# Four parameter vectors spread by TensorE from one 2 KB row, GpSimd's bias add taken forward, and eleven more products of zeros before the graph stage

## The chip, the cores and the metric

One Trainium2 chip, all 8 cores, one program on each. The work is split by graphs: each core has 8 of the 64 graphs and nothing is exchanged. The metric is the device time in microseconds of the slowest core. About 1% is what a measurement of this kernel can tell from no change.

## The reference, cut to what matters

```python
# x: (64, 128, 128) float32; adj: (64, 128, 128) int32 with values 0 and 1; R = 4 relations
x = x + gnn(layernorm(x), adj, weight, bias)   # masks = (adj == r+1), h = masks @ x, y = sum_r h_r @ weight_r + bias
x = x + ffn(layernorm(x), ln_w, ln_b, W, b)    # 30 steps of the line below

def step(h):
    h = h + 0.01 * tanh(h)
    h = h * sigmoid(h)
    h = layernorm(h) * ln_w + ln_b
    return h @ W.T + b
```

The four vectors of this case are the graph stage's `bias`, then `ln_w`, `ln_b` and `b`, each of 128 numbers.

## The kernel before, in words

Everything of a core's 8 graphs stays in SBUF. Graphs are handled in pairs, "duos" (four of them, j = 0 to 3), and two duos make a "wave". The program has three stages.

Loading. SyncE's queue issues x in three pieces (duo 0, duo 1, duos 2 and 3), then the graph weights `gw_sb`, then the four vectors as one broadcast to all 128 partitions (`rows`, 128 copies of 2 KB, 256 KB in all), then `fw_sb`. ScalarE's queue issues the adjacency in the same three pieces and then loads its table.

Prologue: the graph stage and the first layer norms. VectorE takes statistics of x (`statistics`, L397), finds the reciprocal root by three short operations (`root_step`, L415, L422, L426), and lays the four masks of a wave (`masks`, L465) between them. The masks of wave 0 need both casts of the adjacency, which ScalarE makes (L329). `high` (L452) and `low` (L459) write the normed x in two float16 parts. TensorE begins with eleven products of zeros (`warm_up`, L610), which compute nothing that is used. Then `gather` (L592) multiplies a part by the four masks of a graph, one product of 512 columns; a graph has two such products, so four graphs of a wave have eight. ScalarE copies the result out of PSUM (`copy_h`, L343), `weigh` (L604) multiplies by the four weights, and VectorE's `add_gnn` (L495) adds y to `xg`, which is x plus the bias. GpSimd writes `xg` (`with_bias`, L285) and scales `fw_sb` by `ln_w` and `ln_b` (L293, L294); ahead of these it casts the second half of the adjacency (L282). TensorE's order in the prologue is: 8 gathers of wave 0, three weighs, 2 gathers of graphs 4 and 5, the fourth weigh, 6 gathers, two weighs, two transposes of the weights, two weighs.

Loop. 30 steps over all four duos; nothing of the change lies in it.

Each engine runs its own list of instructions in the order in which it is written, and waits on semaphores by name. What stands behind a waiting instruction on its engine waits too. A float32 product shows as two records on TensorE in the profile, a float16 product as one.

The change touches the lists of all five engines ahead of the loop. On SyncE's queue the broadcast of `rows` goes (L251). On ScalarE a load of 2 KB comes ahead of the three adjacency loads and a copy ahead of the casts. On TensorE the product with ones, and further products of zeros, come ahead of the first gather. On GpSimd the order of L282 to L294 is changed. VectorE gets one memset.

Of the kernel before, what the change touches and what calls it, by code (L numbers as in the profile page):

```python
# [33 lines left out]
P = 128  # L34
# [5 lines left out]
DUOS = GRAPHS // DUO  # L40
WAVES = 2
PER_WAVE = DUOS // WAVES
# [47 lines left out]


WARM_AT_START = 11
WARM_BEFORE_STEPS = 10


# [3 lines left out]
SUM_BY_DVE = (1, 2)  # L99
SUM_BY_PE = (0, 3)  # L100

N_WEIGHT_DMAS = 2
H_BANKS = 4


def build(nc, x, adj_t, gw, vectors, fw, out):
    ctx = ExitStack()
    with ctx:
        def sb(name, shape, dt=FP32):
            return ctx.enter_context(nc.sbuf_tensor(name, shape, dt))  # L110

        def sem(name):
            return ctx.enter_context(nc.semaphore(name))

        def sems(name, n):
            return [sem(f"{name}{i}") for i in range(n)]


        ident = sb("ident", [P, P])
        gw_sb = sb("gw_sb", [P, R, P])  # L120
        rows = sb("rows", [P, 4, P])
        gb_row, lnw_row, lnb_row, fb_row = (rows[:, k] for k in range(4))
        fw_sb = sb("fw_sb", [P, P])
# [13 lines left out]
        adj_in = sb("adj_in", [P, DUOS, DUO, P], I32)  # L137
        adj_b = sb("adj_b", [P, DUOS, DUO, P], F16)
# [24 lines left out]
        def blocks(t):  # L163

            return t.rearrange("p (g k) -> p g k", k=BLOCK)
# [7 lines left out]
        h_ps = [ps[:, 2 + i, :] for i in range(H_BANKS)]  # L173
# [15 lines left out]

        wt_ps = ps[:, 2, 0:P]  # L190
        bt_ps = ps[:, 3, 0:P]
        warm_ps = ps[:, 3, 0:P]


        x_loaded = sems("x_loaded", 3)
        adj_loaded = sems("adj_loaded", 3)
        weights_loaded = sem("weights_loaded")
        gw_loaded = sem("gw_loaded")
        zeros_ready = sem("zeros_ready")
        zeroed = sem("zeroed")  # L200
        scan_ready = sem("scan_ready")
        ident_ready = sem("ident_ready")
        adj_cast = sems("adj_cast", 3)
# [33 lines left out]
        def load(engine, tile, source, duos, loaded):  # L237
            a, b = duos
            piece = source[:, a * DUO:b * DUO, :].rearrange("p (j g) c -> p j g c", g=DUO)
            engine.dma_start(tile[:, a:b], piece).then_inc(loaded, 16)  # L240
# [4 lines left out]
        @block.sync  # L245
        def _(sp):
            load(sp, x_in, x, (0, 1), x_loaded[0])
            load(sp, x_in, x, (1, 2), x_loaded[1])
            load(sp, x_in, x, (2, 4), x_loaded[2])
            sp.dma_start(gw_sb[:], gw).then_inc(gw_loaded, 16)  # L250
            sp.dma_start(rows[:], vectors.rearrange("(a k) c -> a k c", a=1).to_broadcast([P, 4, P])).then_inc(  # L251
                weights_loaded, 16)
            sp.dma_start(fw_sb[:], fw).then_inc(weights_loaded, 16)
            for w in range(WAVES):
                for j in range(w * PER_WAVE, (w + 1) * PER_WAVE):
                    sp.wait_ge(o_ready[j], 1)
                for g in BY_ACT:
                    if g // WAVE == w:
                        sp.wait_ge(biased[g], STEPS)
                sp.dma_start(out[:, w * WAVE:(w + 1) * WAVE, :].rearrange("p (j g) c -> p j g c", g=DUO),  # L260
                             o_sb[:, w * PER_WAVE:(w + 1) * PER_WAVE]).then_inc(stored, 16)
            sp.wait_ge(stored, 16 * WAVES)


        @block.gpsimd
        def _(pool):
            nc.gpsimd.memset(ident[:], 0.0).then_inc(zeroed, 1)
            nc.gpsimd.memset(factors[:], 0.0).then_inc(zeroed, 1)
            nc.gpsimd.memset(coefs[:], 0.0).then_inc(zeroed, 1)
            pool.wait_ge(zeroed, 3)  # L270
            nc.gpsimd.affine_select(out=ident[:], in_=ident[:], compare_op=ALU.not_equal, fill=1.0, base=0,
                                    pattern=[[-1, P]], channel_multiplier=1).then_inc(ident_ready, 1)

            for w in range(WAVES):
                nc.gpsimd.memset(blocks(factors[:, w])[:, :, ONE_AT], 1.0)
            for i, factor in enumerate(ROOT_FACTORS):
                for k, c in enumerate(IN_POWERS):
                    last = nc.gpsimd.memset(blocks(coefs[:, i])[:, :, 3 * k], c * factor * math.sqrt(P))
            last.then_inc(scan_ready, 1)

            pool.wait_ge(adj_loaded[2], 16)
            nc.gpsimd.tensor_copy(adj_b[:, PER_WAVE:], adj_in[:, PER_WAVE:]).then_inc(adj_cast[2], 1)  # L282

            def with_bias(j):
                nc.gpsimd.tensor_tensor(xg[:, j], x_in[:, j], gb_row.unsqueeze(1).to_broadcast([P, DUO, P]),  # L285
                                        ALU.add).then_inc(xg_ready[j], 1)

            pool.wait_ge(weights_loaded, 16 * N_WEIGHT_DMAS)
            for loaded in x_loaded:
                pool.wait_ge(loaded, 16)  # L290
            for j in range(PER_WAVE):
                with_bias(j)
            nc.gpsimd.tensor_tensor(fw_w[:], fw_sb[:], lnw_row, ALU.mult).then_inc(fw_scaled, 1)  # L293
            nc.gpsimd.tensor_tensor(fw_b[:], fw_sb[:], lnb_row, ALU.mult).then_inc(fw_scaled, 1)  # L294
            for j in range(PER_WAVE, DUOS):
                with_bias(j)

            pool.wait_ge(b_raw_ready, 1)
            for j in range(DUOS):
                pool.wait_ge(x1_ready[j], 1)  # L300
                nc.gpsimd.tensor_tensor(x1b[:, j], x1[:, j], b_raw[:].unsqueeze(1).to_broadcast([P, DUO, P]),
                                        ALU.add).then_inc(x1b_ready[j], 1)

            def add_bias(i, g):
                j, e = divmod(g, DUO)
                final = i == STEPS - 1
                pool.wait_ge(scaled[g], i + 1)
                nc.gpsimd.tensor_tensor((o_sb if final else H)[:, j, e], V[:, j, e],  # L308
                                        x1b[:, j, e] if final else b_row[:], ALU.add).then_inc(biased[g], 1)

            pool.wait_ge(b_row_ready, 1)
            for i in range(STEPS):
                for g in BY_ACT:
                    add_bias(i, g)
# [2 lines left out]
        @block.scalar  # L317
        def _(act):

            load(act, adj_in, adj_t, (0, 1), adj_loaded[0])  # L320
            load(act, adj_in, adj_t, (1, 2), adj_loaded[1])
            load(act, adj_in, adj_t, (2, 4), adj_loaded[2])
            act.wait_ge(ident_ready, 1)
            nc.scalar.activation(warm[:], ident[:, 0:1], ACT.Silu)


            for j in range(PER_WAVE):
# [62 lines left out]
        def _(dve):  # L390
            stt, tt, ts = nc.vector.scalar_tensor_tensor, nc.vector.tensor_tensor, nc.vector.tensor_scalar

            nc.vector.memset(zeros[:], 0.0).then_inc(zeros_ready, 1)

            def statistics(j, src):

                nc.vector.bn_stats(st[:, j], src[:, j].rearrange("p g c -> p c g")).then_inc(  # L397
                    stats_ready[j // PER_WAVE], 1)
# [184 lines left out]
        def _(pe):  # L583
            def gather(g, c):

                j, e = divmod(g, DUO)
                pe.wait_ge((hi_ready, lo_ready)[c][j], 1)
                if c == 0:
                    pe.wait_ge(mask_ready[j // PER_WAVE], R)
                    if g >= H_BANKS:  # L590
                        pe.wait_ge(h_copied, g - H_BANKS + 1)
                done = nc.tensor.matmul(h_ps[g % H_BANKS], part[:, c, j, e], mask[:, g].rearrange("p r n -> p (r n)"),  # L592
                                        start=(c == 0), stop=(c == PARTS - 1))
                if c == PARTS - 1:
                    done.then_inc(h_summed, 1)
# [12 lines left out]
            def warm_up(n):  # L608
                for _ in range(n):
                    nc.tensor.matmul(warm_ps, zeros[:], zeros[:], start=True, stop=True)  # L610

            pe.wait_ge(zeros_ready, 1)
            warm_up(WARM_AT_START)


            for j in (0, 1):
                for c in range(PARTS):
                    for e in range(DUO):
                        gather(j * DUO + e, c)
            for g in (0, 1, 2):  # L620
                weigh(g)
            gather(4, 0)
            gather(5, 0)
            weigh(3)
            gather(4, 1)
# [17 lines left out]
            def h_plus_tanh(i, j):  # L643
# [5 lines left out]
                if i == 0 and j == 0:  # L649
                    warm_up(WARM_BEFORE_STEPS)  # L650
                pe.wait_ge(tanh_ready[j], i + 1)
# [56 lines left out]
```

## Time and profile before

| | us |
|---|---|
| median of the 3 runs shown (lowest, highest) | 172.93 (172.67, 174.46) |
| the profiled execution, its own time | 171.13 |
| its span, first to last instruction of its slowest core (core 2) | 169.3 |
| spans of the other cores | 166.5 to 169.0 |
| PE, DVE, ACT, POOL busy (core 2) | 161.3, 153.8, 140.2, 37.2 |

The span leaves out 1.83 us of the profiled execution's own time. PE is TensorE, DVE is VectorE, ACT is ScalarE, POOL is GpSimd, SP is SyncE; a name with a q is the engine's own queue of DMA issues. Times within a trace are counted from the span's start on that core. Busy shares of the whole span say little here, since the loop takes most of it.

### The profile page before, as it was taken

To read this page: it belongs to the slowest core of one execution; us is meant where nothing else is said; L and a number is where in the kernel's file an instruction comes from. 1 tells how busy PE (TensorE), PEld (TensorE's weight loads), DVE (VectorE), ACT (ScalarE), POOL (GpSimd) and SP (SyncE) were. 2 spreads that over 40 slices of the span, in tenths; PEclk is the share of its full clock that TensorE was granted. 3 is DMA by queue.
4 is the path that set the end of the run, shared out by engine and by line. 5 is a ranking of instruction groups with operands and counts; after the bars stand their busy time and mean duration, and the time that the engine had idled before them with its cause. 6 is when DMAs were issued, how large, how long until landed. Compare 5 with 4: busy or idle time off the path is not lost.

```text
span 169.3 us, 3736 instructions; the slowest of 8 cores (166.5 to 169.3 us)
## 1 busy us (share of the span) xinstructions
PE 161.3 (95%) x1084; PEld 139.9 (83%) x1084; DVE 153.8 (91%) x601; ACT 140.2 (83%) x441; POOL 37.2 (22%) x101
## 2 busy tenths in 40 slices
PE   7469999999999999999999999999999999999992
PEld 7329897878888988888888888888888888988882
DVE  1399879999999999999999999999999999999993
ACT  4066518989999999999999999999999999999991
POOL 4074060122222221112222222111222222221112
PEclk9999999999999999999999999999999999999999
DMA  5910000000000000000000000000000000000003
GB/s 100 252 36 0 6 0 0 2 2 4 0 2 0 4 0 0 2 6 0 0 0 4 2 2 0 0 4 0 0 2 4 2 0 0 0 6 0 0 0 124
DMA packets 1603, 2.38 MB, mean 14 GB/s; under 512 B 176, under 2 KB 816, under 8 KB 1584
## 3 DMA queue, kind: packets, MB, share of 16 engines
q1 hardware_dynamic: 1152, 1.64, 3.8%
q10 hardware_dynamic: 432, 0.52, 1.1%
q8 instruction: 8, 0.13, 0.3%
q14 instruction: 11, 0.09, 0.2%
HBM read 1.64 MB, written 0.52 MB: 13 GB/s over the span
## 4 chain that ended last, share of the span: by engine, by line
DVE 46%; ACT 29%; issue 11%; PE 8%; DMA 3%; ACTq 0%; DVEq 0%; SPq 0%
DVE st L397 26%; ACT T L362 19%; DVE root L426 9%; ACT V L379 5%; ACT G L367 5%; PE ps L604 4%; DVE factors L415 4%; DMA x_in<-in_x 3%; PE ps L592 3%; DVE factors L422 3%; DVE H L556 2%; DVE H L505 1%; DVE part L452 1%; DVE o_sb L556 1%; ACTq L378 0%
## 5 line engine op out<-in xcount | busy, mean ns | idle before, releaser
L663 PE MATMUL ps<-w_eff,g_t 128*128 128x128 f32 x480 | 64.4, 287 | 0.0
L663 PEld LDWEIGHTS ps<-w_eff,g_t 128*128 128x128 f32 x480 | 59.0, 190 | 1.9
L556 DVE SCALAR_TENSOR_TENSOR H<-ps,root,b_row 128x128 f32<-128x128 f32 x174 | 50.3, 345 | 0.8
L308 POOL TENSOR_TENSOR H<-V,b_row 128x128 f32<-128x128 f32 x58 | 26.4, 455 | 111.1 <-ACT V L379 111.0
L397 DVE BATCH_NORM_STATS2 st<-G 128x6 f32<-128x256 f32 x120 | 45.3, 423 | 4.2 <-ACT G L367 0.3
L362 ACT ACTIVATE T<-H 128x256 f32<-128x256 f32 x120 | 43.2, 408 | 4.1 <-DVE H L505 3.5
L652 PE MATMUL ps<-T,ident 128*128 128x256 f32 x120 | 37.6, 395 | 0.0
L648 PE MATMUL ps<-H,ident 128*128 128x256 f32 x120 | 35.9, 381 | 0.1
L371 ACT COPY g_t<-ps 128x256 f32<-128x256 f32 x120 | 35.9, 396 | 0.0
L657 PE MATMUL ps<-ident,G 128*128 128x128 f32 x240 | 32.3, 277 | 0.0
L657 PEld LDWEIGHTS ps<-ident,G 128*128 128x128 f32 x240 | 27.6, 140 | 4.7
L379 ACT ACTIVATE V<-ps,root 128x128 f32<-128x128 f32 x60 | 22.0, 367 | 10.3 <-DVE root L426 8.8
L652 PEld LDWEIGHTS ps<-T,ident 128*128 128x128 f32 x120 | 20.2, 189 | 7.6 <-ACT T L362 6.2
L540 DVE TENSOR_TENSOR U<-H,T 128x256 f32<-128x256 f32 x60 | 22.6, 417 | 0.1
L367 ACT ACTIVATE G<-ps 128x256 f32<-128x256 f32 x60 | 22.4, 374 | 0.0
L648 PEld LDWEIGHTS ps<-H,ident 128*128 128x128 f32 x120 | 18.5, 190 | 4.0 <-DVE H L505 0.5
L367 ACT ACTIVATE G<-U 128x256 f32<-128x256 f32 x60 | 21.3, 404 | 0.0
L426 DVE TENSOR_TENSOR_SCAN root<-factors,coefs 128x64 f32<-128x64 f32 x64 | 18.5, 290 | 0.0
L415 DVE TENSOR_SCALAR factors<-st 128x16 f32<-128x16 f32 x64 | 11.6, 181 | 0.2
L422 DVE TENSOR_SCALAR factors<-factors 128x40 int32<-128x40 int32 x64 | 10.8, 168 | 0.0
L592 PE MATMUL ps<-mask,part 128*128 128x512 f16 x16 | 5.6, 502 | 3.7 <-DVE mask L465 3.7
L604 PEld LDWEIGHTS ps<-gw_sb,h_sb 128*128 128x128 f32 x64 | 8.2, 201 | 0.7 <-issue 0.3
(46 smaller groups left out, 65.2 us busy)
## 6 DMA issues: line engine op xcount, KB each, us to landing
out<-o_sb SPq DMA_DIRECT2D x2, 256.0 KB, 2.2
adj_in<-in_adj ACTq DMA_DIRECT2D x2, 128.0 KB, 4.4
x_in<-in_x SPq DMA_DIRECT2D x2, 128.0 KB, 4.2
x_in<-in_x SPq DMA_DIRECT2D x1, 256.0 KB, 6.7
adj_in<-in_adj ACTq DMA_DIRECT2D x1, 256.0 KB, 6.8
gw_sb<-in_L_gnn_weight SPq DMA_DIRECT2D x1, 256.0 KB, 6.8
rows<-in_vectors SPq DMA_DIRECT2D x1, 256.0 KB, 6.9
fw_sb<-in_L_ffn_W SPq DMA_DIRECT2D x1, 64.0 KB, 6.8
```

Of the source, the lines that this page charges most:

```text
L308: nc.gpsimd.tensor_tensor((o_sb if final else H)[:, j, e], V[:, j, e], x1b[:, j, e] if final else b_row[:], ALU.add).then_inc(biased[g], 1)
L362: nc.scalar.activation(T[:, j], H[:, j], ACT.Tanh, scale=1.0 / HSCALE).then_inc(tanh_ready[j], 1)
L367: nc.scalar.activation(G[:, j], source, ACT.Silu, scale=1.0 / HSCALE).then_inc(silu_ready[j], 1)
L371: nc.scalar.copy(g_t[:, j], gt_ps[j]).then_inc(gt_ready[j], 1)
L379: nc.scalar.activation(V[:, j, e], result_ps(g), ACT.Copy, scale=root_of(g)).then_inc(scaled[g], 1)
L397: nc.vector.bn_stats(st[:, j], src[:, j].rearrange("p g c -> p c g")).then_inc(stats_ready[j // PER_WAVE], 1)
L426: nc.vector.tensor_tensor_scan(root[:, w], factors[:, w], coefs[:, factor_of(n)], 0.0, ALU.mult, ALU.add).then_inc(root_op[w], 1)
L556: done = stt(out=(o_sb if final else H)[:, j, e], in0=result_ps(g), scalar=root_of(g), in1=x1b[:, j, e] if final else b_row[:], op0=ALU.mu ...
L648: nc.tensor.matmul(u_ps[j], ident[:], H[:, j], start=True, stop=False)
L652: nc.tensor.matmul(u_ps[j], ident[:], T[:, j], start=False, stop=True).then_inc(sum_ready[j], 1)
L657: last = nc.tensor.transpose(gt_ps[j][:, e], G[:, j, e], ident[:])
L663: nc.tensor.matmul(result_ps(g), g_t[:, j, e], w_eff[:], start=True, stop=True).then_inc(product_ready[g], 1)
```

## The change

The vectors come as one row of 512 numbers into one partition, on ScalarE's queue, ahead of the adjacency. TensorE multiplies a row of 128 ones by it, which gives 128 equal rows in PSUM (bank 4, which the third graph's gather uses later and so waits for `rows_ready`). ScalarE copies them to `rows`. GpSimd adds the bias to duos 0 and 1 as soon as `rows` and that piece of x are there, then casts the adjacency, then adds the bias to duos 2 and 3, then scales the weights. The eleven products of zeros at the start become five, the product with ones, and three; eleven more follow once the second piece of the adjacency has landed.

```diff
+WARM_AFTER_LOAD = 11
@@ sync
             sp.dma_start(gw_sb[:], gw).then_inc(gw_loaded, 16)
-            sp.dma_start(rows[:], vectors.rearrange("(a k) c -> a k c", a=1).to_broadcast([P, 4, P])).then_inc(
-                weights_loaded, 16)
             sp.dma_start(fw_sb[:], fw).then_inc(weights_loaded, 16)
@@ gpsimd
+            pool.wait_ge(rows_ready, 1)
+            with_bias(0)
+            with_bias(1)
             pool.wait_ge(adj_loaded[2], 16)
             nc.gpsimd.tensor_copy(adj_b[:, PER_WAVE:], adj_in[:, PER_WAVE:]).then_inc(adj_cast[2], 1)
-            pool.wait_ge(weights_loaded, 16 * N_WEIGHT_DMAS)
-            for loaded in x_loaded:
-                pool.wait_ge(loaded, 16)
-            for j in range(PER_WAVE):
-                with_bias(j)
+            with_bias(2)
+            with_bias(3)
+            pool.wait_ge(weights_loaded, 16)
             nc.gpsimd.tensor_tensor(fw_w[:], fw_sb[:], lnw_row, ALU.mult).then_inc(fw_scaled, 1)
             nc.gpsimd.tensor_tensor(fw_b[:], fw_sb[:], lnb_row, ALU.mult).then_inc(fw_scaled, 1)
-            for j in range(PER_WAVE, DUOS):
-                with_bias(j)
@@ scalar
+            act.dma_start(vectors_in[:], vectors.rearrange("(a k) c -> a (k c)", a=1)).then_inc(vectors_loaded, 16)
             load(act, adj_in, adj_t, (0, 1), adj_loaded[0])
...
             nc.scalar.activation(warm[:], ident[:, 0:1], ACT.Silu)
+            act.wait_ge(rows_spread, 1)
+            nc.scalar.copy(rows[:].rearrange("p k c -> p (k c)"), rows_ps).then_inc(rows_ready, 1)
@@ vector
             nc.vector.memset(zeros[:], 0.0).then_inc(zeros_ready, 1)
+            nc.vector.memset(one_row[:], 1.0).then_inc(one_row_ready, 1)
@@ tensor
             pe.wait_ge(zeros_ready, 1)
-            warm_up(WARM_AT_START)
+            warm_up(WARM_AT_START // 2)
+            pe.wait_ge(vectors_loaded, 16)
+            pe.wait_ge(one_row_ready, 1)
+            nc.tensor.matmul(rows_ps, one_row[:], vectors_in[:], start=True, stop=True).then_inc(rows_spread, 1)
+            warm_up(WARM_AT_START // 3)
+
+            pe.wait_ge(adj_loaded[1], 16)
+            warm_up(WARM_AFTER_LOAD)
```

`with_bias(j)` now waits for the piece of x that holds duo j (`x_loaded[min(j, 2)]`); the gather of graph 2 waits for `rows_ready`.

GpSimd's list before, from the cast of the adjacency (`adj_b`) to the first instruction that waits for the prologue's end; `xg` is x plus the bias, `fw_w` and `fw_b` the scaled weights:

```order
L282 CAST adj_b<-adj_in 128x512 [waits adj_loaded2]
L285 TENSOR_TENSOR xg<-x_in,rows 128x256 [waits x_loaded1,x_loaded2,x_loaded0,weights_loaded]
L285 TENSOR_TENSOR xg<-x_in,rows 128x256
L293 TENSOR_TENSOR fw_w<-fw_sb,rows 128x128
L294 TENSOR_TENSOR fw_b<-fw_sb,rows 128x128
L285 TENSOR_TENSOR xg<-x_in,rows 128x256 x2
```

And the same stretch of GpSimd's list now:

```order
L288 TENSOR_TENSOR xg<-x_in,rows 128x256 [waits x_loaded0,rows_ready]
L288 TENSOR_TENSOR xg<-x_in,rows 128x256 [waits x_loaded1]
L295 CAST adj_b<-adj_in 128x512 [waits adj_loaded2]
L288 TENSOR_TENSOR xg<-x_in,rows 128x256 [waits x_loaded2] x2
L299 TENSOR_TENSOR fw_w<-fw_sb,rows 128x128 [waits weights_loaded]
L300 TENSOR_TENSOR fw_b<-fw_sb,rows 128x128
```

The same seven instructions stand there; two of the adds have moved ahead of the cast, and only the scaling of the weights still waits for the last load.

TensorE's list before, from its start to the first weigh (`part` and `mask` are a gather's operands, `gw_sb` and `h_sb` a weigh's):

```order
L610 MATMUL ps<-zeros 128x128 [waits zeros_ready]
L610 MATMUL ps<-zeros 128x128 x10
L592 MATMUL ps<-mask,part 128x512 [waits mask_ready0,hi_ready0] x2
L592 MATMUL ps<-mask,part 128x512 [waits lo_ready0] x2
L592 MATMUL ps<-mask,part 128x512 [waits mask_ready0,hi_ready1] x2
L592 MATMUL ps<-mask,part 128x512 [waits lo_ready1] x2
```

And TensorE's list now, over the same stretch:

```order
L620 MATMUL ps<-zeros 128x128 [waits zeros_ready]
L620 MATMUL ps<-zeros 128x128 x4
L626 MATMUL ps<-vectors_in,one_row 128x512 [waits one_row_ready,vectors_loaded]
L620 MATMUL ps<-zeros 128x128 x3
L620 MATMUL ps<-zeros 128x128 [waits adj_loaded1]
L620 MATMUL ps<-zeros 128x128 x10
L602 MATMUL ps<-mask,part 128x512 [waits mask_ready0,hi_ready0] x2
L602 MATMUL ps<-mask,part 128x512 [waits lo_ready0] x2
L602 MATMUL ps<-mask,part 128x512 [waits rows_ready,mask_ready0,hi_ready1]
L602 MATMUL ps<-mask,part 128x512 [waits mask_ready0,hi_ready1]
L602 MATMUL ps<-mask,part 128x512 [waits lo_ready1] x2
```

The gathers keep their order; ahead of them the eleven products of zeros have become nineteen, with two waits for loads and the product with ones between them.

## Rows read from the trace of the kernel before

**Rows 1.** The cores: span, mean granted clock of TensorE

```profile
core 2: 169.3 us, clock 1.000
...
core 4: 166.5 us, clock 1.000
```

**Rows 2.** The chain that ended last, core 2, prologue: start us, us, what

```profile
1.18 5.66 DMA x_in<-in_x
...
22.92 0.43 DVE x L495
```

**Rows 3.** The timeline of VectorE, core 4: start us, us, instruction, idle before

```profile
20.00 0.42 DVE L495 TENSOR_TENSOR x<-ps,xg 128x256 f32<-128x256 f32 x1 [0.24 <-PE ps L604]
```

**Rows 4.** The timeline of TensorE, core 2

```profile
1.06 5.06 PE L610 MATMUL ps<-zeros 128*128 128x128 f32 x22 [1.06 <-DVE zeros L393]
9.84 3.57 PE L592 MATMUL ps<-mask,part 128*128 128x512 f16 x8 [3.72 <-DVE mask L465]
13.21 3.20 PE L604 MATMUL ps<-gw_sb,h_sb 128*128 128x128 f32 x24
16.25 0.59 PE L592 MATMUL ps<-mask,part 128*128 128x512 f16 x2
...
22.65 0.60 PE L648 MATMUL ps<-H,ident 128*128 128x256 f32 x2
23.09 2.39 PE L610 MATMUL ps<-zeros 128*128 128x128 f32 x20
```

**Rows 5.** The timeline of TensorE, core 3

```profile
7.50 0.59 PE L592 MATMUL ps<-mask,part 128*128 128x512 f16 x2 [1.39 <-DVE mask L465]
8.25 1.47 PE L592 MATMUL ps<-mask,part 128*128 128x512 f16 x6 [0.16 <-DVE part L459]
9.56 2.84 PE L604 MATMUL ps<-gw_sb,h_sb 128*128 128x128 f32 x24
```

**Rows 6.** The timeline of TensorE, core 5

```profile
8.47 3.79 PE L592 MATMUL ps<-mask,part 128*128 128x512 f16 x8 [3.20 <-DVE mask L465]
12.05 4.00 PE L604 MATMUL ps<-gw_sb,h_sb 128*128 128x128 f32 x24
```

**Rows 7.** Stretches of core 5: length, PE PEld DVE ACT POOL busy, granted clock, DMA share, GB/s

```profile
8.50:12.00 3.50, 3.46 (x8) 1.23 (x9) 3.46 (x10) 2.01 (x6) 3.00 (x6) 0.50 0.02 5
```

**Rows 8.** The timeline of ScalarE, core 2

```profile
0.74 1.38 ACTq L240 DMA_DIRECT2D adj_in<-in_adj  x3
...
7.04 0.41 ACT L329 CAST adj_b<-adj_in 128x256 f16<-128x256 int32 x1 [3.00 <-DMA adj_in<-in_adj]
...
11.31 1.08 ACT L343 ACTIVATE h_sb<-ps 128x512 f32<-128x512 f32 x2 [1.04 <-PE ps L592]
```

**Rows 9.** The timeline of ScalarE, core 5

```profile
6.06 0.41 ACT L329 CAST adj_b<-adj_in 128x256 f16<-128x256 int32 x1 [1.96 <-DMA adj_in<-in_adj]
```

**Rows 10.** The timeline of VectorE, core 2, first wave and the start of the second

```profile
7.33 0.18 DVE L415 TENSOR_SCALAR factors<-st 128x16 f32<-128x16 f32 x1
7.55 0.29 DVE L465 TENSOR_SCALAR mask<-adj_b 128x512 f16<-128x512 f16 x1
...
8.51 0.98 DVE L452 TENSOR_SCALAR part<-x_in,st,root 128x128 f16<-128x128 f32 x2
...
9.62 0.59 DVE L452 TENSOR_SCALAR part<-x_in,st,root 128x128 f16<-128x128 f32 x2
...
11.58 0.60 DVE L415 TENSOR_SCALAR factors<-st 128x16 f32<-128x16 f32 x1
```

**Rows 11.** The timeline of GpSimd, core 2

```profile
8.55 0.61 POOL L282 CAST adj_b<-adj_in 128x512 f16<-128x512 int32 x1 [5.99 <-DMA adj_in<-in_adj]
9.95 2.19 POOL L285 TENSOR_TENSOR xg<-x_in,rows 128x256 f32<-128x256 f32 x2 [0.80 <-DMA fw_sb<-in_L_ffn_W]
```

**Rows 12.** The page's DMA issues: KB each, median us from issue to landing

```profile
x_in<-in_x SPq DMA_DIRECT2D x2, 128.0 KB, 4.2
...
rows<-in_vectors SPq DMA_DIRECT2D x1, 256.0 KB, 6.9
```

More of the change, by code:

```diff
@@ L100 @@
 SUM_BY_PE = (0, 3)
-N_WEIGHT_DMAS = 2
 H_BANKS = 4
@@ L120, in build @@
         gw_sb = sb("gw_sb", [P, R, P])
+        vectors_in = sb("vectors_in", [1, 4 * P])
+        one_row = sb("one_row", [1, P])
         rows = sb("rows", [P, 4, P])
@@ L191, in build @@
         bt_ps = ps[:, 3, 0:P]
+        rows_ps = h_ps[2]
         warm_ps = ps[:, 3, 0:P]
@@ L200, in build @@
         zeroed = sem("zeroed")
+        vectors_loaded = sem("vectors_loaded")
+        one_row_ready = sem("one_row_ready")
+        rows_spread = sem("rows_spread")
+        rows_ready = sem("rows_ready")
         scan_ready = sem("scan_ready")
@@ L279, in _, with with_bias @@
             last.then_inc(scan_ready, 1)
+            def with_bias(j):
+                pool.wait_ge(x_loaded[min(j, 2)], 16)
+                nc.gpsimd.tensor_tensor(xg[:, j], x_in[:, j], gb_row.unsqueeze(1).to_broadcast([P, DUO, P]),
+                                        ALU.add).then_inc(xg_ready[j], 1)
+            pool.wait_ge(rows_ready, 1)
+            with_bias(0)
+            with_bias(1)
             pool.wait_ge(adj_loaded[2], 16)
             nc.gpsimd.tensor_copy(adj_b[:, PER_WAVE:], adj_in[:, PER_WAVE:]).then_inc(adj_cast[2], 1)
-            def with_bias(j):
-                nc.gpsimd.tensor_tensor(xg[:, j], x_in[:, j], gb_row.unsqueeze(1).to_broadcast([P, DUO, P]),
-                                        ALU.add).then_inc(xg_ready[j], 1)
-            pool.wait_ge(weights_loaded, 16 * N_WEIGHT_DMAS)
-            for loaded in x_loaded:
-                pool.wait_ge(loaded, 16)
-            for j in range(PER_WAVE):
-                with_bias(j)
+            with_bias(2)
+            with_bias(3)
+            pool.wait_ge(weights_loaded, 16)
             nc.gpsimd.tensor_tensor(fw_w[:], fw_sb[:], lnw_row, ALU.mult).then_inc(fw_scaled, 1)
             nc.gpsimd.tensor_tensor(fw_b[:], fw_sb[:], lnb_row, ALU.mult).then_inc(fw_scaled, 1)
-            for j in range(PER_WAVE, DUOS):
-                with_bias(j)
             pool.wait_ge(b_raw_ready, 1)
@@ L589, in gather @@
                     pe.wait_ge(mask_ready[j // PER_WAVE], R)
+                    if g == 2:
+                        pe.wait_ge(rows_ready, 1)
                     if g >= H_BANKS:
```

## The prediction, as it was put on record

> **What bounds the kernel now.** I read the cores first, then the chain of waits, then the timelines engine by engine. The cores differ: core 2 needs 169.3 us, core 4 166.5 us [rows 1]. The chain shows where: in the prologue it runs from the landing of the second piece of x, 5.66 us after its issue, to `add_gnn(3)` on VectorE (L495) at 22.92 us [rows 2]. On core 4 the same instruction starts at 20.00 us [rows 3]. 169.3 - 22.92 = 146.4 and 166.5 - 20.00 = 146.5: behind this marker all is alike. The span is the marker plus 146.4, and the change can only work ahead of the marker.
>
> From the first gather at G to the marker TensorE is the bound on the slow cores, and its rate decides. On core 2 the first eight gathers follow each other until the weighs begin: 13.21 - 9.84 = 3.37 us; the weighs take until 16.25, 3.04 us; from there to the marker are 6.67 us [rows 2, 4]. On core 3 the same gathers, with two waits for VectorE's `low` among them, need 9.56 - 7.50 = 2.06 us and the weighs 2.84 us, of which 0.16 us is the overlap that core 2 shows too (13.21 + 3.20 - 16.25), so 2.68 us [rows 4, 5]. On core 5 they need 12.05 - 8.47 = 3.58 us and 4.00 - 0.16 = 3.84 us [rows 6], and there the page gives the granted clock of the stretch as 0.50, the lower level, 1.2 GHz [rows 7]. Core 2's eight gathers take 3.57 us where core 5's take 3.79, so I read its clock from the durations as low too, although its mean is given as 1.000 [rows 1, 4, 6]. What went before: TensorE had been idle 3.72 us on core 2, 3.20 us on core 5, 1.39 us on core 3 [rows 4 to 6]. The products of zeros say the same: 22 records in 5.06 us at the start, 20 in 2.39 us later, while TensorE is kept busy [rows 4].
>
> So a warm start gives marker = G + 2.06 + 2.68 + 6.67 = G + 11.4, and the low clock costs core 2 (3.37 - 2.06) + (3.04 - 2.68) = 1.67 us and core 5 (3.58 - 2.06) + (3.84 - 2.68) = 2.68 us. Core 5's marker is 12.05 + 4.00 - 0.16 + 6.67 = 22.56 us, only 0.36 us before core 2's, though its adjacency came 0.98 us earlier (casts at 6.06 and 7.04 us) [rows 6, 8, 9].
>
> **The products of zeros.** Eleven at the high clock take 11 x 0.24 = 2.6 us (a product is two records), at the low one 5.06 us [rows 4]. They start when the second piece of the adjacency lands, about 7.0 us on core 2, after the other three have ended. At the high clock they end at 9.6 us, ahead of the gather at 9.84: they cost nothing and the idle time of 3.72 us is gone. I take this, as TensorE has then worked since 1.06 us nearly without a break. What remains idle ahead of the gather is below core 3's 1.39 us, which the clock outlived. The worth is -1.67 us on core 2, -2.68 on core 5. At the low clock they would end at 12.1 us: a rival below.
>
> **The row of vectors.** Its landing is not in the trace. The fastest load of x (the mean of two is 4.2, the other took 5.66) landed 2.7 us after issue; the broadcast that it replaces took 6.9 us [rows 2, 12]. I take 2.7, as it is issued first: 0.74 + 2.7 = 3.4 us. Five products of zeros end at 1.06 + 5 x 0.46 = 3.4 us too. The product with ones has 512 columns; one of 256 starts 0.44 us ahead of the next (22.65 and 23.09) [rows 4], so 0.9 us at the high clock and 1.8 us at the low. I take 1.8: core 2 is at low pace until the zeros end at 6.1 us [rows 4]. Ready at 5.2 us; ScalarE's copy is half of 1.08 us [rows 8], 5.8 us. Behind it on ScalarE wait the two casts, 0.41 us each [rows 8], so the second can end no earlier than 6.6 us. On core 2 it ends at 7.45 anyway [rows 8]: nothing lost. On core 5 it ended at 6.47 [rows 9]: 0.13 us. A core whose loads came earlier loses more, but has it to spare. The adjacency is issued one DMA later, 1.38 / 3 = 0.46 us [rows 8]; between none and all of this may show in its landing.
>
> The memset of ones on VectorE stands ahead of its wait for x and costs nothing. Without the broadcast 256 KB less come in, so the last load, for which GpSimd waited 0.80 us, comes earlier [rows 11]; the weights' scaling is not late today and gains nothing.
>
> **GpSimd's adds.** Today they start at 9.95 us, in the second wave [rows 11]. Now duo 0 is added from 5.8 us and duo 1 from 6.9 us, at 1.1 us each (2.19 / 2) at most, just where VectorE does the first roots and masks on the way to G. Beside GpSimd VectorE's instructions are held: the two of L452 at 8.51, beside the cast that starts at 8.55, took 0.98 us where the next two took 0.59; L415 took 0.60 us beside the adds and 0.18 at 7.33 with GpSimd idle [rows 10, 11]. A hold is 0.4 us by both. I count one for duo 1's add, +0.42 us on G, and half of another (0.21) for duo 2's add, which may now follow the cast at 9.2 us while `low` is still due. What this takes from the second wave (L415's 0.42 us and the like) gains nothing, since TensorE is the bound there. The bounds are none and three whole operations, 0 to 2.8 us (1.1 + 1.1 + 0.61).
>
> The Trainium skill, "SBUF — State Buffer", section "SBUF: two separate sides", speaks against this part: VectorE, in some modes or with two SBUF inputs, and GpSimd take one port pair in turn, for a whole instruction, and the loser stands still. The 0.42 us agree in kind, and by the rule a hold could last as long as the add itself. The sum would then have 1.1 us in place of 0.42; that is the fourth case below.
>
> **The sum.** If all lands as in this execution, core 2 has -1.67 + 0.42 = -1.25, marker 21.67, and core 5 -2.68 + 0.13 + 0.42 = -2.13, marker 20.43. Which core is last depends on the slowest landing of eight, which is not fixed: one core had 7.04, another 6.06. I take the middle, 21.05, and add the half hold: marker 21.3, 1.6 us earlier than 22.92. Span 167.7, and with the 1.83 us outside it 169.5 in place of 171.13. The median of the runs is 1.80 above the profiled execution; I carry the difference over: 172.93 - 1.6 = 171.3 us. Its own range is -0.8 (late landing, a hold and a half) to -2.1, 170.8 to 172.1.
>
> **The rivals.**
>
> Loads early on all cores. Without the broadcast x and the adjacency could land on every core as on core 4. For it: 256 KB less. Against it: the broadcast was issued behind them. Then the row's chain sets the casts, 6.6 us; the first mask follows 0.1 later, as on core 2 (7.45 to 7.55), and G 9.84 - 7.55 - 0.42 (the hold already in it) + 0.42 = 2.29 us on: G 9.0, marker 20.4, -2.5: 170.4 us. If the product with ones also ran at the high clock, -3.4: 169.5.
>
> The zeros in the way. If TensorE is still, or again, at low pace when the adjacency lands, eleven products hold the first gather until 12.1 us. The eight gathers then run without a wait, 0.3 us quicker than core 3's: 12.1 + 11.4 - 0.3 = 23.2, +0.3 on core 2. If the clock rises half-way, 22.0: -0.9. For it: core 2 kept low pace through 5.06 us of zeros. About 172.6.
>
> The row late: the slower end. ScalarE takes its list in order, so the casts, which today need nothing but their loads, wait for the row, its product and its copy. If the row lands like the broadcast, 6.9 us after issue, at 7.6, the product ends at 9.4, the copy at 10.0, the casts at 10.8, and G is 13.2, +3.4 us against -1.67: 174.6 us. It decides from the point where G is 9.84 + 1.67 = 11.5, that is a row that lands after about 5.9 us, 5.2 after its issue. Against it: it is first in its queue and 2 KB long.
>
> The holds eat it. Two holds of 1.1 us in place of 0.42 and 0.21 turn core 2's -1.67 into +0.5: 173.4; one of them leaves -0.6: 172.3. This is what the change would be if only the order of GpSimd mattered.
>
> **How the numbers follow.** The forecast has 0.50, early loads 0.20, zeros in the way 0.13, holds 0.10, the row late 0.07. About 1% (1.7 us) is what a measurement here can tell from no change, so the border is at 171.2, and the forecast's own range lies over it: 0.24 of its 0.50 below. With early loads 0.20 and 0.01 of the others, faster is 0.45. The row late gives 0.06 and the holds 0.02: slower 0.08. The rest, 0.47, is within 1%. The range runs from the lower end of early loads, 169.4, to 173.2, which takes in the zeros and most of the holds and leaves the late row out.
>
> **What would show it.** Right: the first eight gathers start at 9 to 10.5 us on the slowest core and take about 2.1 us until the weighs, the products of zeros end before them, the casts start after 5.8 us, and the marker lies at 20.4 to 22.1 us with 146.4 us behind it. Wrong: gathers of 0.43 us each on a late core, zeros that end after the masks, casts that begin after 7.5 us with the adjacency long there, VectorE's L415, L422 or L452 at 1 us or more beside GpSimd, or a loop of another length.

## The result, and the profile after

The changed kernel takes 173.02 us (median of 20 runs, 172.0 to 173.5), the kernel before 172.62 us (20 runs, 170.31 to 174.46). The ratio is 1.0061, 95% interval 1.0039 to 1.0083: slower by 0.6%, within the 1% of "no change", where 171.3 us and a gain of 1.6 us had been forecast. The ratio is not the quotient of the two medians, because it leaves out the executions of the kernel before that ran in a slower state, in which the cores of a die show a lower clock. The profiled execution took 172.8 us with these spans (before: [rows 1]):

```profile
core 2: 170.8 us, clock 0.997
...
core 4: 170.0 us, clock 1.000
```

All eight cores now need 170.0 to 170.8 us: the quick ones have lost most. The timeline of TensorE on core 2 answers [rows 4]:

```profile
1.05 2.50 PE L620 MATMUL ps<-zeros 128*128 128x128 f32 x10 [1.05 <-DVE zeros L400]
3.49 2.07 PE L626 MATMUL ps<-vectors_in,one_row 1*128 1x512 f32 x2
5.49 1.65 PE L620 MATMUL ps<-zeros 128*128 128x128 f32 x6
8.00 5.06 PE L620 MATMUL ps<-zeros 128*128 128x128 f32 x22 [0.86 <-DMA adj_in<-in_adj]
12.85 1.94 PE L602 MATMUL ps<-mask,part 128*128 128x512 f16 x8
14.63 2.84 PE L614 MATMUL ps<-gw_sb,h_sb 128*128 128x128 f32 x24
```

The first gather starts at 12.85 us instead of 9.84, behind a block of zeros that ran at low pace to its end. The gathers then run at the high clock: 14.63 - 12.85 = 1.78 us in place of 3.37. As in the prediction, the clock of core 2 is read here from durations; the granted clock is given as 1.00 for both stretches. ScalarE on core 2 answers [rows 8]:

```profile
5.59 0.58 ACT L331 COPY rows<-ps 128x512 f32<-128x512 f32 x1 [1.47 <-PE ps L626]
6.08 0.41 ACT L336 CAST adj_b<-adj_in 128x256 f16<-128x256 int32 x1
7.97 0.41 ACT L336 CAST adj_b<-adj_in 128x256 f16<-128x256 int32 x1 [1.49 <-DMA adj_in<-in_adj]
```

The row is copied by 6.2 us (5.8 forecast), and the second cast still waits 1.49 us for its load. That cast starts at 7.28 to 8.05 us on all cores. VectorE on core 2 answers [rows 10], then GpSimd answers [rows 11]:

```profile
8.48 0.29 DVE L473 TENSOR_SCALAR mask<-adj_b 128x512 f16<-128x512 f16 x1 [2.67 <-ACT adj_b L336]
...
9.80 0.68 DVE L452 SCALAR_TENSOR_TENSOR mean_r<-st,root 128x4 f32<-128x4 f32 x1
10.41 1.24 DVE L460 TENSOR_SCALAR part<-x_in,st,root 128x128 f16<-128x128 f32 x2
11.57 0.56 DVE L473 TENSOR_SCALAR mask<-adj_b 128x512 f16<-128x512 f16 x1
12.05 0.59 DVE L460 TENSOR_SCALAR part<-x_in,st,root 128x128 f16<-128x128 f32 x2
...
23.98 0.42 DVE L503 TENSOR_TENSOR x<-ps,xg 128x256 f32<-128x256 f32 x1 [0.64 <-PE ps L614]
```

```profile
6.26 1.40 POOL L288 TENSOR_TENSOR xg<-x_in,rows 128x256 f32<-128x256 f32 x2 [3.70 <-ACT rows L331]
9.12 0.61 POOL L295 CAST adj_b<-adj_in 128x512 f16<-128x512 int32 x1 [1.46 <-DMA adj_in<-in_adj]
9.69 1.46 POOL L288 TENSOR_TENSOR xg<-x_in,rows 128x256 f32<-128x256 f32 x2
11.11 0.46 POOL L299 TENSOR_TENSOR fw_w<-fw_sb,rows 128x128 f32<-128x128 f32 x1
11.52 0.46 POOL L300 TENSOR_TENSOR fw_b<-fw_sb,rows 128x128 f32<-128x128 f32 x1
```

From the first mask to the end of the last of wave 0 VectorE needs 12.13 - 8.48 = 3.65 us; before it was 2.14 (7.55 to the 9.69 where the last mask ended). GpSimd is busy beside it from 9.12 to 11.98 us: the pair of L460 takes 1.24 us, and 0.59 once GpSimd is done.

The account on core 2, in terms of the marker (the start of the last `add_gnn`): first mask 0.93 us later (8.48 - 7.55), masks 1.51 us longer, the zeros 0.57 us past them (12.85 - 12.13, where 0.15 was usual), together G, the start of the first gather, comes 3.01 us later; from G to the marker it is 11.13 instead of 13.08 us, -1.95. The marker moves from 22.92 to 23.98, +1.06. The span grew by 1.5: the missing 0.4 us lie in the loop, told last.

The DMA issues of core 2 show the trade (KB, median us to landing). Before, x's two small pieces took 4.2 us [rows 12] and the adjacency's two as in the first line here; the other two lines are after:

```profile
adj_in<-in_adj ACTq DMA_DIRECT2D x2, 128.0 KB, 4.4
...
x_in<-in_x SPq DMA_DIRECT2D x2, 128.0 KB, 3.2
adj_in<-in_adj ACTq DMA_DIRECT2D x2, 128.0 KB, 5.2
```

### The profile page after: what moved, and what is told of

It reads as the page before. It is cut to its first block, busy times and chain, and to the rows that moved or that the text cites. A ratio compares the mean times of both kernels' runs of the same rounds, so it can differ in the third digit from the quotient of the medians.

```text
span 170.8 us, 3774 instructions; the slowest of 8 cores (170.0 to 170.8 us)
## 1 busy us (share of the span) xinstructions
PE 165.7 (97%) x1102; PEld 143.0 (84%) x1102; DVE 153.8 (90%) x602; ACT 140.6 (82%) x442; POOL 36.2 (21%) x101
## 2 busy tenths in 40 slices
DMA packets 1462, 2.14 MB, mean 13 GB/s; under 512 B 161, under 2 KB 801, under 8 KB 1442
## 4 chain that ended last, share of the span: by engine, by line
DVE 43%; ACT 31%; issue 11%; PE 9%; DMA 4%; ACTq 1%; DVEq 0%
DVE st L405 25%; ACT T L369 20%; DVE root L434 9%; ACT G L374 5%; ACT V L386 5%; PE ps L614 4%; DVE factors L423 4%; DMA adj_in<-in_adj 4%; PE ps L620 3%; DVE factors L430 3%; PE ps L602 2%; DVE H L564 2%; DVE H L513 1%; ACT g_t L378 1%; DVE o_sb L564 1%
## 5 line engine op out<-in xcount | busy, mean ns | idle before, releaser
L548 DVE TENSOR_TENSOR U<-H,T 128x256 f32<-128x256 f32 x60 | 22.7, 418 | 0.1
L620 PEld LDWEIGHTS ps<-zeros 128*128 128x128 f32 x58 | 10.7, 282 | 3.8 <-issue 1.5
L620 PE MATMUL ps<-zeros 128*128 128x128 f32 x58 | 11.6, 379 | 1.9 <-DVE zeros L400 1.1
L423 DVE TENSOR_SCALAR factors<-st 128x16 f32<-128x16 f32 x64 | 11.2, 175 | 0.2
```

## The experiments

Ratios are to the kernel before on the same chip, with 95% intervals. "Slowest" is the slowest core of the profiled execution.

**b1, the load alone.** The kernel before with only the extra load.

```diff
+act.dma_start(vectors_in[:], ...)   # ahead of the adjacency; not used
```

> The kernel before, with nothing added but the 2 KB load of the row ahead of the three adjacency loads on ScalarE's queue (the row is not used, the broadcast stays). Theory 1, the order of the loads: the second piece of the adjacency lands with the later group, ScalarE's second cast starts at 7.3 to 8.1 us on most cores (4.2 to 7.0 before, 7.3 to 8.1 with the whole change), and the time is 0.3 to 1.5 us longer than before. Rival, the missing broadcast or chance moved it: the second cast stays at 4.2 to 7.0 us on most cores and the time is within 0.3 us of before.

Measured: 1.0157 (1.0095 to 1.0219). The second cast starts at 7.04 to 8.69 us on all eight cores (4.24 to 7.04 before), with the broadcast still there. On core 6:

```profile
5.14 0.40 ACT L333 CAST adj_b<-adj_in 128x256 f16<-128x256 int32 x1 [1.01 <-DMA adj_in<-in_adj]
8.69 0.40 ACT L333 CAST adj_b<-adj_in 128x256 f16<-128x256 int32 x1 [3.15 <-DMA adj_in<-in_adj]
```

With 2 KB in front the earliest of the eight second casts starts 2.8 us later and the latest 1.65 us later, and the kernel is slower by more than with the whole change.

**e1, no block of zeros; e2, GpSimd late; e3, both eased.**

```diff
-pe.wait_ge(adj_loaded[1], 16); warm_up(WARM_AFTER_LOAD)      # e1
+pool.wait_ge(lo_ready[1], 1)   # e2, e3: cast first, then this wait, then the four adds
-WARM_AFTER_LOAD = 11
+WARM_AFTER_LOAD = 5            # e3 alone
```

> The change without its eleven products of zeros behind the load. Theory 2, two costs side by side: the masks of wave 0 end at 11.5 to 12.2 us whether the zeros are there or not, so the gathers start there, 0 to 0.9 us earlier than with zeros, but at the low clock: the first eight take 3.3 to 3.6 us instead of 1.8 to 2.1 and the weighs up to 3.9, the marker lies at 24.3 to 25.5 us and the time is 0.5 to 1.7 us longer than with the whole change (some 1.0 to 2.2% over before with it). Rival, the zeros alone cost: the gathers start up to 0.9 us earlier at the high clock, the marker lies at 22.9 to 23.2 us and the time is 0.5 to 0.9 us shorter than with the whole change.

> The change with GpSimd's adds moved behind VectorE's first wave (the cast first, then a wait for the low part of duo 1, then the four adds and the scaling). Theory 2: VectorE's masks of wave 0 end at 10.0 to 10.7 us instead of 11.7 to 12.1, but TensorE is in the eleven products of zeros until 11.8 to 12.9 us, so the first gather, the marker (23.1 to 24.0 us) and the time stay within 0.4 us of the whole change. Rival, the holds alone cost: the first gather starts at 10.1 to 10.8 us and the time is 1.2 to 1.8 us shorter than with the whole change. If the masks' end does not move, VectorE was not held by GpSimd.

> As the run with GpSimd's adds behind the first wave, with five products of zeros behind the load instead of eleven. Theory 2: the five end at 9.6 to 10.4 us at the low clock, about when the masks end (10.0 to 10.7 us); the gathers start at 10.1 to 10.8 us, and if the clock has risen by then the marker lies at 21.5 to 22.3 us and the time is 1.2 to 2.0 us shorter than with the whole change, 0.3 to 1.2 us shorter than before; if it has not, the gathers take 3.4 us and the time is as with the whole change. Rival, neither holds nor zeros cost anything: the marker stays at 23.1 to 24.0 us though both ends moved.

Measured: e1 1.0134 (1.008 to 1.0188): the gathers start with the masks (10.4 to 11.6 us) but at the low pace on every core, markers 23.7 to 24.9 us against 23.1 to 24.0 in the change. The zeros earn more than they cost. e2 1.005 (1.0022 to 1.0078), as the change: the masks end at 10.05 to 11.18 us, about 1 us earlier than in the change, and the zeros hold the gather. On core 0 the last mask ended at 10.05:

```profile
7.37 5.03 PE L619 MATMUL ps<-zeros 128*128 128x128 f32 x22 [0.23 <-DMA adj_in<-in_adj]
12.22 1.90 PE L601 MATMUL ps<-mask,part 128*128 128x512 f16 x8
```

So the zeros and the holds lie side by side in time, and easing the holds alone shows nothing in the time. e3 1.003 (0.9997 to 1.0063) missed the 1.2 us or more that had been expected of it: the gathers start at 10.0 to 11.3 us, but on cores 0, 1 and 6 they take 3.40 to 3.57 us at low pace, and on core 7, at the high clock, TensorE then waits 1.13 us for VectorE's second wave, beside which the adds now run:

```profile
12.42 2.84 PE L613 MATMUL ps<-gw_sb,h_sb 128*128 128x128 f32 x24
16.39 0.60 PE L601 MATMUL ps<-mask,part 128*128 128x512 f16 x2 [1.13 <-DVE part L459]
```

**e4, e5, v2: the row elsewhere.** Behind the adjacency, its copy behind the casts (e4); on GpSimd's own queue (e5); there too, with the copy between the casts, the paced zeros of b2 below and the adds for duos 2 and 3 behind the first wave (v2).

```diff
-act.dma_start(vectors_in[:], ...)            # from the head of ScalarE's queue
+act.dma_start(vectors_in[:], ...)            # e4: behind its third load
+nc.gpsimd.dma_start(vectors_in[:], ...)      # e5, v2: ahead of GpSimd's memsets
```

> The change with the row's load issued behind the three adjacency loads on ScalarE's queue, and its copy behind the two casts. Theory 1, the order of the loads: the second cast starts at 4.2 to 7.0 us again, as before, and the masks of wave 0 end earlier than with the whole change; the row lands at 4 to 7 us, and its product and the zeros behind it end no earlier than about 11.5 to 13 us where the row is late, so part of that is lost to TensorE's own order: marker 22.0 to 23.8 us, time 0 to 1.2 us shorter than with the whole change. Rival, the missing broadcast moved the adjacency: the second cast stays at 7.3 to 8.1 us.

> The change with the row's load issued by GpSimd's own queue, ahead of its memsets, instead of ScalarE's. Theory 1: with ScalarE's queue free the second cast starts at 4.2 to 7.3 us again (but no earlier than 6.5, behind the copy of the row), the masks of wave 0 end at 8.5 to 10.9 us, and the eleven products of zeros, which start at 7.1 us or with the landing, hold the first gather until 10.5 to 12.3 us: slowest core's marker 22.0 to 23.4 us, time 0.3 to 1.4 us shorter than with the whole change. Rival, any load in front delays the adjacency: the second cast stays at 7.3 to 8.1 us and the time is as with the whole change.

> All three put right: the row's load on GpSimd's queue, its copy between the two casts, the paced products of zeros, and GpSimd's adds for duos 2 and 3 behind VectorE's first wave (those for 0 and 1 as the row lands). By the theories: second cast at 4.5 to 7.3 us, masks end 6.8 to 9.6 us, first gather within 0.4 us of it at the high clock, slowest core's marker 20.4 to 21.7 us, time 1.2 to 2.4 us shorter than before. If the time is not shorter than that of the kernel before with paced zeros alone, the row brings nothing of its own.

Measured: 1.0289 (1.0244 to 1.0335), 1.0188 (1.0147 to 1.0228), 1.0143 (1.0103 to 1.0183): all worse. In e4 the second cast is back at 4.7 to 7.5 us, so the order of loads moved it, not the missing broadcast. But a row that isn't first is itself late, and TensorE's list waits for it; core 5 of e4:

```profile
5.70 0.41 ACT L334 CAST adj_b<-adj_in 128x256 f16<-128x256 int32 x1 [1.15 <-DMA adj_in<-in_adj]
10.21 0.59 ACT L336 COPY rows<-ps 128x512 f32<-128x512 f32 x1 [4.11 <-PE ps L626]
```

In e5 it lands 5.9 us after issue (median of the page), and the casts stand behind it. This is the prediction's rival "The row late", met in other kernels than the change. In v2 the row's copy stands between the casts, and the second cast starts at 7.3 to 9.4 us.

**b2, b3, e6, v3: the zeros by themselves.** b2 is the kernel before with six products paced by the masks, b3 with the block of eleven, e6 the change with the paced six, v3 is b2 with GpSimd's adds behind the first wave.

```diff
+pe.wait_ge(adj_loaded[1], 16); warm_up(2)
+for k, n in ((1, 2), (2, 1), (3, 1)):
+    pe.wait_ge(mask_ready[0], k); warm_up(n)
```

> The kernel before with six more products of zeros, two behind the second piece of the adjacency and four paced by the masks (two, one, one), so that TensorE is kept at work and never holds the first gather for more than half a us. Theory, the clock is the worth of the change: the first gathers start within 0.4 us of the masks' end on every core and take 1.8 to 2.3 us with the weighs at 2.8, the marker of the slowest core lies at 20.8 to 22.0 us, and the time is 0.6 to 1.8 us shorter than before. Rival, six products spread so are not enough: the gathers of the late cores stay at 3.4 to 3.6 us and the time is within 0.4 us of before.

> The kernel before with the eleven products of zeros behind the second piece of the adjacency and nothing else of the change. The prediction's theory, they end before the masks or nearly: slowest core's marker 21.0 to 21.8 us, time 1.0 to 2.0 us shorter than before. Theory 2, on a late core they run at the low clock for 4.2 to 5.1 us from 6 to 7 us on and end at 10.5 to 12.1 us, 0.7 to 2.2 us after the masks, and the gathers then run at the high clock: slowest core's marker 22.0 to 23.3 us, time within 0.8 us of before.

> The change with its eleven products of zeros in one block replaced by six, two behind the load and four paced by the masks. Theory 2: the second cast stays at 7.3 to 8.1 us and GpSimd's holds stay, so the masks end at 10.4 to 12.2 us, but the first gather follows them within 0.4 us at the high clock: markers 0.2 to 1.0 us earlier than with the whole change, slowest at 22.6 to 23.6 us, time 0.2 to 1.0 us shorter than with the whole change and within 0.8 us of before. Rival, six are not enough there: gathers of 3.4 us and a time 0.5 to 1.5 us longer than with the whole change.

> The kernel before with the paced products of zeros and GpSimd's adds held back until VectorE's first wave is through. Theory on the holds: they only change place. The low parts of duo 0 come up to 1.0 us earlier on late cores (first two gathers to the next six within 0.9 us instead of 1.7), but the adds then run beside the second wave, whose high parts come later: slowest core's marker within 0.5 us of the run with paced zeros alone (21.1 to 22.1 us), time within 0.5 us of it. Rival, holds in the first wave alone cost: marker 20.4 to 21.0 us and 0.6 to 1.2 us shorter.

Measured: b2 0.9952 (0.9915 to 0.9989), slowest marker 21.64; b3 0.9967 (0.9937 to 0.9996), slowest 22.48; v3 0.9934 (0.9904 to 0.9965). In b2 every core's gathers run at the high clock; core 6 shows what is left, a wait between the first two gathers and the rest for VectorE's `low`, whose two instructions (L459) run beside GpSimd's adds:

```profile
6.47 2.00 PE L610 MATMUL ps<-zeros 128*128 128x128 f32 x12 [0.35 <-DMA adj_in<-in_adj]
9.27 0.59 PE L592 MATMUL ps<-mask,part 128*128 128x512 f16 x2 [0.80 <-DVE mask L465]
10.98 1.47 PE L592 MATMUL ps<-mask,part 128*128 128x512 f16 x6 [1.12 <-DVE part L459]
...
9.97 1.55 DVE L459 TENSOR_TENSOR part<-xn,part 128x256 f16<-128x256 f32 x2
9.23 1.42 POOL L285 TENSOR_TENSOR xg<-x_in,rows 128x256 f32<-128x256 f32 x2 [0.83 <-DMA fw_sb<-in_L_ffn_W]
```

In b3 the block runs at the high clock on core 0 (22 records in 2.72 us from 7.29), as the prediction had it for the change. Not so everywhere: on core 4, whose masks end at 6.64 us, it holds the first gather until 8.94. e6 is 1.0158 (1.0115 to 1.0202), a miss: on cores 1 to 5 the gathers are slow again (3.29 to 3.79 us). Why is not shown: on cores 0 and 7 six products spread over the same 2.93 us are followed by gathers at the high pace. In v3, as expected, the holds changed place and the time stays near that of b2: the wait between gathers, 1.12 us on core 6 of b2, is 0.17 us on core 3 of v3, and there a wait of 0.92 us for the second wave's high parts appears.

**b4, which load is in the way.** b1 with SyncE's third load held.

```diff
+sp.wait_ge(x_loaded[0], 16)          # ahead of the 256 KB load of x and all behind it
 load(sp, x_in, x, (2, 4), x_loaded[2])
```

> The kernel before with the 2 KB load ahead of the adjacency, and SyncE's third load of x (256 KB) and those behind it held until the first piece of x has landed. Theory 1a, the second piece of the adjacency is late because the 256 KB load of x is now issued ahead of it: with that load out of the way the second cast starts at 4.2 to 5.6 us on most cores, and the third piece of x lands later than 8 us. Rival 1b, a fifth load is late wherever it stands, or a load behind the small one is: the second cast stays at 7.0 to 8.7 us on most cores. The time is in either case 1 to 3 us longer than before, as x's second half comes later.

Measured: 0.9944 (0.9908 to 0.9981), faster than before although the small load is there. The second cast starts at 4.8 to 6.6 us, on three cores as the first theory had it and on five between the two, and on the mean of the cores 1.9 us earlier than in b1; the time had been expected longer. With these loads held, the small one in front costs little. What it had changed in b1 is the order of issue: on core 2 the adjacency's second piece was issued at 1.17 us and the 256 KB load of x at 1.65 before, at 1.67 and 1.64 in b1. The loads behind the 256 KB one were held too; that it was this one is argued from the order and not shown. The hold does not speed the adjacency by itself: v4 below has it without the row, and its second casts start at 4.4 to 6.4 us, those of b2 at 4.4 to 6.5.

**e7, e8, e9: the change mended step by step.** The held load (e7), the paced zeros as well (e8), GpSimd's adds behind the first wave as well (e9).

> The change, with SyncE's third load of x and those behind it held until the first piece of x has landed. Theory: the second cast starts at 6.4 to 6.8 us (right behind the copy of the row and the first cast) instead of 7.3 to 8.1, the masks of wave 0 end at 8.4 to 10.5 us, and the block of zeros, which starts near 7.1 us, still holds the first gather until 10.7 to 12.2 us: slowest core's marker 22.2 to 23.2 us, time 0.3 to 1.2 us shorter than with the whole change, within 0.8 us of before. Rival, the landing was not what made the change slow: time within 0.3 us of the whole change though the casts are earlier.

> As e7, with the block of eleven zeros replaced by the six paced ones. Theory: the first gather follows the masks (8.4 to 10.5 us) within 0.4 us; if the clock is high by then, slowest core's marker 20.3 to 22.0 us and time 1.0 to 2.5 us shorter than before; where it is low, as in the change with paced zeros alone, gathers of 3.4 us and a marker of 22 to 23.5 us, time within 1 us of before.

> As e8 (the change with the third load of x held and paced zeros), with GpSimd's four adds and the scaling behind VectorE's first wave. Theory, GpSimd's holds are what keeps the first wave at 4.2 us: it takes 1.8 to 2.3 us now, the masks end at 8.6 to 9.3 us instead of 11.0 to 11.3, gathers follow within 0.4 us, mostly at the high clock; the adds then run beside the second wave and take back 0.5 to 1.2 us: slowest core's marker 20.8 to 22.0 us, time 1.0 to 2.2 us shorter than e8, within 1.2 us below before. Rival, VectorE's first wave is slow for another reason: the masks end at 10.5 us or later.

Measured: e7 0.9992 (0.9962 to 1.0023), markers 22.6 to 22.8. The casts come early, the first mask at 6.9 us, but the masks end at 11.0 to 11.2 on every core, later than expected. On core 2 four of VectorE's instructions in a row take 0.72 to 0.80 us beside GpSimd's (its rows behind the dots):

```profile
7.10 0.72 DVE L431 TENSOR_SCALAR factors<-factors 128x40 int32<-128x40 int32 x1
7.74 0.74 DVE L474 TENSOR_SCALAR mask<-adj_b 128x512 f16<-128x512 f16 x1
8.40 0.80 DVE L435 TENSOR_TENSOR_SCAN root<-factors,coefs 128x64 f32<-128x64 f32 x1
9.13 0.77 DVE L474 TENSOR_SCALAR mask<-adj_b 128x512 f16<-128x512 f16 x1
...
6.26 1.51 POOL L289 TENSOR_TENSOR xg<-x_in,rows 128x256 f32<-128x256 f32 x2 [3.71 <-ACT rows L332]
7.72 0.61 POOL L296 CAST adj_b<-adj_in 128x512 f16<-128x512 int32 x1
8.29 1.45 POOL L289 TENSOR_TENSOR xg<-x_in,rows 128x256 f32<-128x256 f32 x2
```

e8 1.0083 (1.005 to 1.0115): gathers or weighs at the low pace on four of eight cores. e9 1.0003 (0.9968 to 1.0039): with GpSimd's adds out of the first wave (its cast, at 8.18 us on core 0, stays in it) the same instructions are short on core 0, and the masks end at 8.7 to 9.4 us, 1.8 us after the first began on core 0 and up to 2.2 on the others:

```profile
7.11 0.18 DVE L430 TENSOR_SCALAR factors<-factors 128x40 int32<-128x40 int32 x1
7.20 0.29 DVE L473 TENSOR_SCALAR mask<-adj_b 128x512 f16<-128x512 f16 x1
7.40 0.28 DVE L434 TENSOR_TENSOR_SCAN root<-factors,coefs 128x64 f32<-128x64 f32 x1
7.60 0.27 DVE L473 TENSOR_SCALAR mask<-adj_b 128x512 f16<-128x512 f16 x1
```

**v4, v5: without the row.** The kernel before with held load and paced zeros (v4), and with GpSimd's adds late as well (v5).

> The kernel before with the paced zeros and the held third load of x, without the row, with the broadcast and GpSimd's old order. Theory: second cast at 4.2 to 6.0 us on every core, slowest core's marker 20.0 to 21.3 us, time 1.5 to 3.0 us shorter than before. If e8 is shorter than this one, the row and GpSimd's new order have a worth of their own; if not, they have none.

> As v4 (the kernel before with paced zeros and the held third load of x), with GpSimd's adds behind VectorE's first wave. Theory: the holds only change place, slowest core's marker 20.5 to 21.6 us, time within 0.6 us of v4 (169.6 to 170.8 us).

Measured: v4 170.2 us, 0.9908 (0.9873 to 0.9943), the best here; v5 0.9959 (0.9925 to 0.9993), its slowest marker at 22.27 us (21.46 in v4) and later than expected: the late adds alone bring nothing. e9, which has the row besides, is at 1.0003; e8, which is v4 with the row and GpSimd's new order, is at 1.0083: these two parts of the change brought no gain in any version tried.

## Why the prediction was wrong, step by step

173.02 us lies inside the stated range, 169.4 to 173.2, but not by what the forecast said: its own case, 170.8 to 172.1 us, did not come about, and the range reached so far because it took in the zeros and most of the holds.

- **Where the time is decided: right but for the loop.** With the gathers at the high clock the marker is G + 11.1 us on core 2 (11.4 forecast), and the way from G to the marker became 1.95 us shorter (1.67 forecast). The difference is that these late gathers had no wait among them, 1.78 us against the 2.06 taken from core 3.
- **The row's own chain: right.** Five zeros, product, copy and cast came within 0.4 us of the sum; the product took 2.0 us (1.8).
- **The landing of the adjacency: the first step that failed.** The forecast said that between none and all of the delay of one DMA, 0.46 us, may show, and its sum took the middle of core 2 and core 5, whose second casts start at 7.04 and 6.06 us: 6.55 for the slowest core. It was 8.05, and 7.28 for the quickest: the spread over the cores, on which the middle was built, is gone. b1 shows that the small load alone does it, b4 that holding the 256 KB load of x and those behind it undoes it.
- **GpSimd's adds: the term that was mis-sized most.** 0.42 + 0.21 us were put; on core 2 the masks took 1.51 us longer. The adds of duos 0 and 1, of which one had been counted, took 1.40 us together, not 1.1 each, and ended at 7.66 us, before the first mask. The holding fell to the cast and the adds behind it, because no wait lies between them now. e7 and e9 give a size for the first wave: from the first mask to the end of the last 4.1 to 4.3 us with all of GpSimd's list beside it, 1.8 to 2.2 with the cast alone. The rule of the Trainium skill, "SBUF — State Buffer", section "SBUF: two separate sides", that the loser waits for a whole instruction, describes e7's rows better than the 0.42 us did: 0.72 to 0.80 us for instructions of 0.18 to 0.29, beside operations of 0.6 to 0.8.
- **The zeros "cost nothing": failed.** The block took 4.13 to 5.06 us, not 2.6. It held the gather 0.57 us past the masks on core 2, not at all on core 4 and some 1.4 us on cores 0 and 5; where it held little, the later masks hid it. The rival with this mechanism, "The zeros in the way", was right in kind: it put the first gather at 12.1 us, which was 12.85. That its time, about 172.6 us, comes near 173.02 is partly luck, as the late landing and the longer masks are not in it.
- **The loop, "all is alike": failed by 0.4 us.** Behind the marker core 2 needs 146.8 us, 146.4 before. Core 1 of the kernel before had needed 146.9 already.

The gain of the clock was there and was spent on the landing, the holds and the zeros. e7 takes away the late landing alone and comes to 0.9992. Between e8 (1.0083) and e9 (1.0003) the edit takes only GpSimd's adds out of the first wave; the low pace of four cores goes with them. In its profiled execution e9 loses in the loop what it gains ahead of it: the slowest marker, on core 4, lies at 22.30 us, 0.62 earlier than 22.92, and 147.0 us follow it, 0.62 more than 146.38, so both spans are 169.3 us. What the adds beside its second wave take was not measured.

## What to carry to other kernels

A small load put first isn't free: look at what is now issued ahead of the loads that are waited for, and try holding that back. Here work given to GpSimd early was paid by VectorE where the two met, and moving it behind the first wave moved part of the price to the second; the place to look for is a stretch in which VectorE waits. When two delays end at nearly the same time, take both away before judging either.

## What the runs showed that had not been expected

The loop is 0.47 us longer in the changed kernel: on core 2 the adds of L540 start at 25.88 and 161.95 us before, those of L548 at 26.94 and 163.48 after. Cores 0, 2 and 5 lose it in the same steps. Every kernel that spreads the row has 146.7 us or more behind the marker on every core; those without it have 146.3 to 146.5 at the least, but up to 147.05 on other cores (core 1 of b2), so the length alone does not tell the two kinds apart. In the chain of waits of core 2 after, ScalarE's instruction starts 0.32 us behind its release in such a step:

```profile
67.77 0.29 DVE root L434
68.06 0.02 issue
68.08 0.02 ACTq L385
68.10 0.32 issue
68.42 0.07 ACT V L386
```

The usual gap there is 0.04 us. On core 2 two steps of 30 were longer than the usual 4.69 us by 0.09 us or more before, in the changed kernel five are. What delays the issue stays open; no run here was made to tell. Open too are why the second piece of the adjacency lands so much later behind the 2 KB load (shown is only that holding the 256 KB load and those behind it undoes this), and why the block of zeros stays at low pace on core 2 (5.06 us) although TensorE had worked since 1.05 us with one break, of 0.86 us. In b3 the same block on core 0 was at the high pace from its start at 7.29 us, after a break of 1.26 us.
